# Half of the weight-preparation loads issued from GpSimd instead of SyncE

## The edit

The second load of each piece (`a_ == 1`) is recorded on the engine `gpsimd` instead of `sync`. Nothing else is changed, the declared writes included.

```diff
             for a_ in range(2):
-                op("sync", lambda e, s=stg, i_=i, pc_=pc, aa_=a_:
+                op("sync" if a_ == 0 else "gpsimd",
+                   lambda e, s=stg, i_=i, pc_=pc, aa_=a_:
                    e.dma_start(out=s[:, aa_ * 1024:(aa_ + 1) * 1024],
                                in_=wall[i_, pc_ * 256 + aa_ * 128: pc_ * 256 + (aa_ + 1) * 128, :]),
                    writes=stg_sp, dma=True)
```

## What the kernel has to compute

```python
x = x + attn_a(layernorm(x), wg, wq, wk, wv, out)    # gated linear attention, 16 heads
x = x + ffn(layernorm(x), W_r, W_k, W_v, mu_r, mu_k) # sigmoid(r) * (relu(k)^2 @ W_v)
x = x + attn_b(layernorm(x), W_r, W_k, W_v, W_o, ...) # a scan over time, group norm
x = x + ffn(layernorm(x), W_r, W_k, W_v, mu_r, mu_k) # the same ffn again
# attn_a:
q = feature_map(x @ wq); k = feature_map(x @ wk); v = x @ wv
gate = sigmoid(x @ wg)
kv = einsum('bnhd,bnhe->bhde', k, v)
z = 1.0 / (einsum('bnhd,bhd->bnh', q, k.sum(axis=1)) + 1e-06)
out = gate * einsum('bnhd,bhde,bnh->bnhe', q, kv, z) @ out_w
```

## The kernel as it stood

| | |
|---|---|
| time, median of 2 runs | 5285.02 us (5223.77 and 5346.26) |
| profiled execution | 5224.02 us |
| its span, slowest core | 5222.5 us |
| VectorE busy | 2654.5 us (51%) |
| TensorE busy | 2609.4 us (50%) |
| ScalarE busy | 887.8 us (17%) |
| GpSimd busy | 209.7 us (4%) |
| DMA engines, mean busy in the first four fortieths of the span | 4, 6, 6, 5 tenths |

### One profiled run, no edit

One profiled execution on the slowest core, in us unless ns is written; L12 is line 12 of the kernel. 1 busy time (PEld: TensorE's weight loads), 2 busy tenths in 40 slices (PEclk: granted clock), 3 DMA queues, 4 the chain that ended last, 5 costly groups with the idle time before them and its releaser, 6 DMA issues.

```text
span 5222.5 us, 43337 instructions; the slowest of 8 cores (5215.8 to 5222.5 us)
## 1 busy us (share of the span) xinstructions
PE 2609.4 (50%) x11346; PEld 1129.6 (22%) x11346; DVE 2654.5 (51%) x3971; ACT 887.8 (17%) x1575; POOL 209.7 (4%) x593
## 2 busy tenths in 40 slices
PE   1366776555523332455547776655654222326455
PEld 0122221122212222322212221212213112214122
DVE  0134434555565566555624444455565666564654
ACT  0122111220221211011102211121111121111110
POOL 0222000000000000000000000000000000000000
PEclk9987887787766666667768887777777666667678
DMA  4665000000000000200050000010010000011001
GB/s 141 206 197 181 1 1 32 17 1 17 33 9 5 5 5 9 73 29 0 1 177 1 1 33 0 0 49 1 1 49 5 5 9 5 5 44 62 0 1 65
DMA packets 49511, 191.59 MB, mean 37 GB/s; under 512 B 4467, under 2 KB 20851, under 8 KB 41332
## 3 DMA queue, kind: packets, MB, share of 16 engines
q1 hardware_dynamic: 33430, 75.57, 4.6%
q10 hardware_dynamic: 4320, 62.92, 3.4%
q0 software_dynamic: 11520, 50.34, 2.7%
HBM read 138.47 MB, written 50.33 MB: 36 GB/s over the span
## 4 chain that ended last, share of the span: by engine, by line
PE 41%; DVE 34%; issue 10%; ACT 7%; DMA 6%; DVEq 1%; ACTq 0%; POOL 0%; SPq 0%; POOLq 0%
PE pb L217 41%; DVE arena L930 4%; DVE arena L745 4%; DVE arena L849 4%; DVE dtmp L399 2%; DMA arena<-wall 2%; DVE arena L741 2%; DMA y<-R 2%; DVE XN L404 2%; DVE XN L504 2%; DVE statw L366 2%; DVE dtmp L499 2%; ACT arena L947 1%; DVE statw L474 1%; ACT xb L342 1%
## 5 line engine op out<-in xcount | busy, mean ns | idle before, releaser
L217 PE MATMUL pb<-arena,ws 128*128 128x256 bf16 (+1 forms) x7680 | 1476.1, 360 | 1403.9 <-DVE arena L849 775.1
L217 PEld LDWEIGHTS pb<-arena,ws 128*128 128x128 bf16 x7680 | 812.9, 108 | 2057.9 <-issue 1599.3
L849 DVE SCALAR_TENSOR_TENSOR arena<-arena,vpp_s,XN 128x256 bf16<-128x256 bf16 x384 | 186.1, 485 | 357.3 <-PE pb L217 319.1
L745 DVE SCALAR_TENSOR_TENSOR arena<-arena,vpp_s,XN 128x512 bf16<-128x512 bf16 x256 | 192.4, 751 | 282.1 <-PE pb L217 256.7
L217 PE MATMUL pb<-XN,ws 128*128 128x512 bf16 x1024 | 280.4, 409 | 63.3 <-DVE XN L504 55.6
L217 PE MATMUL pb<-ws,XN 128*128 128x512 bf16 x1024 | 277.0, 407 | 56.3 <-DVE XN L504 56.3
L342 ACT CAST xb<-R 128x512 bf16<-128x512 f32 x192 | 115.9, 603 | 748.9 <-PE pb L217 748.9
L217 PE MATMUL pb<-xsq,sumb 128*1 128x512 bf16 x320 | 143.6, 458 | 188.3 <-ACT xsq L456 143.3
L930 DVE RECIPROCAL arena<-arena 128x2048 f32<-128x2048 f32 x16 | 207.3, 12954 | 35.1 <-ACT arena L928 35.1
L442 DVE TENSOR_TENSOR R<-R,pb 128x256 f32<-128x256 f32 (+1 forms) x192 | 97.9, 510 | 223.5 <-PE pb L217 223.5
L217 PE MATMUL pb<-statb,onerow 1*128 1x512 bf16 x80 | 40.2, 603 | 338.4 <-DVE statb L373 213.0
(11 more groups left out here) (127 smaller groups left out, 2887.7 us busy)
## 6 DMA issues: line engine op xcount, KB each, us to landing
ws<-wbf ACTq DMA_DIRECT2D x30, 2048.0 KB, 8.5
arena<-wall SPq DMA_DIRECT2D x96, 512.0 KB
wbf<-arena POOLq DMA_DIRECT2D x48, 512.0 KB, 3.9
R<-x SPq DMA_DIRECT2D x16, 1024.0 KB
y<-R POOLq DMA_DIRECT2D x16, 1024.0 KB, 5.1
slabh<-arena POOLq DMA_DIRECT2D x16, 512.0 KB, 3.8
arena<-slabh SPq DMA_DIRECT2D x16, 512.0 KB
hsel<-onerow SPq DMA_DIRECT2D x16, 0.1 KB
```

The source lines that it names most:

```text
L217: e.matmul(out=o, lhsT=l, rhs=r, start=st, stop=sp),
L745: e.scalar_tensor_tensor(out=o, in0=a, scalar=sc, in1=b, op0=ALU.mult, op1=ALU.add),
L849: e.scalar_tensor_tensor(out=o, in0=a, scalar=sc, in1=b, op0=ALU.mult, op1=ALU.add),
```

## Expected

The weight preparation, serial on GpSimd, was to hold up the gate: piece 47's store moves 47 x 2.3 = 108 us, less slack 58 us past the old gate; 5224 + 58 = 5282 us, range 5235 to 5340 us.

## Timing with the edit

Slower: a run takes 2.4% more time than it did.

| | before | after |
|---|---|---|
| median of all runs | 5264.97 us (10 runs) | 5360.47 us (12 runs) |
| fastest run | 5221.84 us | 5349.14 us |
| span of the profiled execution | 5222.5 us | 5348.9 us |
| ratio | | 1.0235, 95% interval 1.0195 to 1.0276 |

The kernel is slower by 2.35% (interval 1.95 to 2.76%); the two profiled spans lie 126 us apart. In some executions the cores of one die ran at a lower granted clock and took longer; where that made the die over 1% longer the execution counts in the medians of all runs, but not in the ratios.

A forecast was written before the change was run, and what follows sets the result against it.

The forecast's parts named there:

- Piece time: In the weight preparation, a piece was to cost GpSimd 10.9 us instead of 8.6 us, 2.3 us more.
- The parts: One piece on GpSimd: store to landing 4.1 us, second load 4.1, cast 1.9, gap 0.6, semaphores 0.2.
- The two waits, not added: ScalarE's first square comes 28 us later, the gate 58 us later; the late start lies inside the gate's shift.
- The gate and its slack: The gate's first eviction, at 543.0 us, needs piece 47's store, landed about 493 us: 50 us of slack.
- GpSimd's queue as such: Loss over 2%: a piece of 11.9 us or more, possible if GpSimd's loads land slower than its stores; chance 0.20.

## Looking back

### Why the prediction was wrong

The forecast was 5282 us, 58 us more than before, with a range of 5235 to 5340 us; the changed kernel takes about 5350 us, 126 us more, which is outside that range. The chance given to more than 2% was 0.20. The direction was right, and so was the mechanism: two waits for the weight preparation, at the start and at the gate, of which the later one sets the end. What failed was the time of one piece of the preparation, 1 MB loaded in two halves, cast and stored.

**Main cause.** In this kernel a GpSimd transfer waits until GpSimd's last one has landed, and GpSimd works in program order; with the second load on GpSimd, a piece is store, load and cast in series. The second loads waited 244.6 us in 47 times for a store to land, the preparation became 176 us longer (last store issued at 673.9 instead of 497.7 us), and ScalarE stood idle 83.80 us at the gate until the store of piece 47 had landed. With the wait of the loads for the stores alone taken away (the loads on a semaphore of their own, still issued by GpSimd) the kernel took 5241 to 5243 us in its five shortest runs instead of 5350.

**Piece time, the step that failed.** I priced the new piece at 10.9 us, the sum of the durations of its parts as if nothing ran beside them, and subtracted 8.6 us, which is the mean of before and holds the pieces that collide with the 2 MB loads of whole matrices. One is a figure without collisions, the other one with. Over the 46 intervals up to piece 47's store (predicted: over 47):

| interval between two stores | before | after | difference |
|---|---|---|---|
| predicted | 8.6 us | 10.9 us | 2.3 us |
| measured, median | 8.08 us | 11.70 us | 3.62 us |
| measured, mean | 8.46 us | 12.42 us | 3.96 us |

So the issue of piece 47's store moved not by 108 us but from 481.85 to 664.40 us, by 182.6 us, 75 us more. Of these, 46 x (8.6 - 8.08) = 24 us come from the mixed comparison, 46 x (11.70 - 10.9) = 37 us from the parts of the new piece, and 46 x (12.42 - 11.70 - 8.46 + 8.08) = 16 us from collisions that cost more; 2 us go the other way, as 46 intervals lie ahead of that store and I had taken 47. Put right alone, neither the first nor the second would have taken the forecast of 5282 us out of its range (5306 and 5319 us); together they do (5343 us).

**The parts.** Against the estimate the store landed in 5.0 us, not 4.1 (a figure that took in the five loads of matrices; the stores alone had 3.9 before); the second load, with nothing beside it, in 3.5 us, not 4.1; the handovers around GpSimd's transfers took about 0.7 us, not 0.2. The load was thus 0.6 us cheaper, and that hid part of the error. The store is slower although less is moved in all. The likely reason is that the cast that releases it now also releases SyncE's next first half, so that the two start 0.4 us apart; before, SyncE's last load had started 2.5 us ahead of the store. First before, then after:

```profile
264.17 0.33 SPq L310 DMA_DIRECT2D arena<-wall  x1
266.71 0.53 POOL L316 DMA_DIRECT2D wbf<-arena  x1 [0.60 <-POOL arena L313]
```

```profile
265.51 0.33 SPq L311 DMA_DIRECT2D arena<-wall  x1
265.93 0.53 POOL L317 DMA_DIRECT2D wbf<-arena  x1 [0.54 <-POOL arena L314]
```

This cause is argued from the comparison of kernels and no run changed that distance alone: with the load recorded ahead of the cast it was about 2 us again, and the stores landed in 3.7 us.

**Collisions.** The intervals more than 2 us over the median were 14.2, 15.2 and 14.3 us before, ahead of piece 47, and 18.6, 19.0, 18.2 and 21.3 us after. The fourth is new ahead of piece 47. Before, the two matrices for the gate and the output were loaded from 480.40 us on, beside the store of piece 47 and the load of piece 48, the last ones; that store landed only 13.0 us after its issue, but still ahead of the gate. GpSimd's timeline before, then the view of that one store's landing, then the timeline after:

```profile
481.85 0.53 POOL L316 DMA_DIRECT2D wbf<-arena  x1 [0.60 <-POOL arena L313]
...
495.16 1.89 POOL L313 CAST arena<-arena 128x2048 bf16<-128x2048 f32 x1 [12.78 <-DMA arena<-wall]
```

```profile
DMA to landing us min/median/max: 13.0/13.0/13.0
```

```profile
537.89 0.53 POOL L311 DMA_DIRECT2D arena<-wall  x1 [9.84 <-DMA wbf<-arena]
546.38 1.89 POOL L314 CAST arena<-arena 128x2048 bf16<-128x2048 f32 x1 [7.96 <-DMA arena<-wall]
...
664.40 0.53 POOL L317 DMA_DIRECT2D wbf<-arena  x1 [0.54 <-POOL arena L314]
```

After, the preparation still has 11 pieces to go up to piece 47, and both a store and the load behind it run beside these matrices, in series; GpSimd waits 9.84 and 7.96 us for them.

**The two waits, not added: right.** I forecast a start 28 us later, lying inside the shift of the gate. It was 43 us later (first square at 242.99 instead of 199.66 us), because I had priced the piece too low, and did lie inside. With only the first 12 pieces changed the kernel lost 47 us and the gate did not wait for a store; with only the last 36 changed it started as before and lost 87 to 90 us. That these two come near 126 us together is no proof of a sum. With the last 36 changed, the delay of the preparation counts at the gate less the slack; in the full change the delay of all 48 counts less the same slack, and the late start doesn't count on top of it.

**The gate and its slack: right, in part by luck.** The gate, the first write of ScalarE into a buffer of the preparation, did wait for the store of piece 47, and ZBG behind it cost nothing more. I had taken 50 us from that store's landing (493 us) to the gate. By the trace it was issued at 481.85 us, not 489, but took 13.0 us to land, not 4.1, beside the matrix load that had started at 480.40 us; it landed at 494.8 us, 46.9 us ahead of the gate's table load at 541.73. The two errors nearly cancel. After, the same store landed 2.9 us behind its issue, at 667.3 us. So the landing moved by 172.5 us, and 172.5 - 46.9 = 125.6 us is the measured shift of the gate. Against the forecast of 58 us, 64.5 us come from the landing (the 75 us of the issue less the 10 us by which this store landed faster than before) and 3 us from the slack.

**GpSimd's queue as such: right that it isn't slower.** For a loss over 2% I had named a piece of 11.9 us or more, and as its condition that GpSimd's loads land slower than its stores. The piece came to 12.42 us in the mean, but the loads landed faster (3.5 against 5.0 us): the condition was the wrong one. Nor did the work of VectorE beside them slow them: it was busy for 0.60 of the 157 us from 93 us on and for 93.47 of the 230 us from 250 us on, and the loads landed in 3.6 and 3.5 us, the stores in 5.0 us in both. By the Trainium skill, "DMA: Bandwidth & Descriptors", section "Anatomy of one DMA — SWDGE (gpsimd) path", a DMA from GpSimd takes about 2.0 us and its bytes over 436e3 per us; an estimate from that page for 512 KB is 3.2 us, and the trace has 3.5 us for a load by itself. The same page, section "Issuing engines are not separate DMA queues", says that DMAs of all issuing engines end on the same 16 DMA engines and interleave. The traces agree: with GpSimd's loads on a semaphore of their own, the store, SyncE's first half and GpSimd's second half start within about 1 us of each other, and the second half lands in 6.3 us in the median instead of 3.5.

### What to carry to other kernels

Before a transfer is moved to another engine, write down what that engine waits for in program order just ahead of it, its own last transfer included: here one inherited wait, not the queue, was worth some 108 us of the kernel's time. If it must be moved, record it ahead of the work that doesn't need it, or give it a semaphore of its own. And compare a sum of durations without collisions with a median, never with a mean that holds the collisions, and add the collisions to both sides. A stage that gets longer also meets transfers in its middle that used to fall at its end.

### What the runs showed of the hardware

The landing of a transfer went with what had started just ahead of it and not with the average load. GpSimd's stores of 512 KB landed in 3.9 us in the median with 197 GB/s moved from 250 to 480 us (before), where another transfer of the same size had begun 2.5 us earlier, and in 5.0 us with only 132 GB/s moved (after), where one had begun 0.4 us earlier. That this distance is the cause is not shown by itself. With the 2 MB load of a matrix in flight, a GpSimd load of 512 KB took 8 to 11 us in the changed kernel instead of 3.5, and a store 13.0 us before the change instead of 3.9.
